# Gate and up of six inner tiles, second token half: seven block products of 256 columns instead of eight

### Which function is being tuned?

```python
h = ada_rms(x, time_emb, ln1_w, ln1_tw)
q, k, v = (h @ Wq.T), (h @ Wk.T), (h @ Wv.T)      # one k and v head
q, k = apply_rope(q, pos_ids), apply_rope(k, pos_ids)
x = res + softmax(q k / sqrt(32)) v @ Wo.T
res = x
h = ada_rms(x, time_emb, ln2_w, ln2_tw)
mlp = silu(h @ Wg.T) * (h @ Wu.T) @ Wd.T
return res + mlp
```

### Which lines change?

For six of the eight inner tiles of the second token half, two tiles of gate (or of up) are one 2x2 block matrix of weights: two tiles by two halves of the features. It is multiplied with a 2x2 block matrix of activations: two halves of the features by two column halves of 256 tokens. That took eight block products of 256 columns, issued as four of 512. Now seven products of 256 columns are made (the scheme of Strassen and Winograd). Four of the weight blocks and four of the activation blocks that enter are sums; GpSimd forms the sums of the weights and VectorE those of the activations, ScalarE and GpSimd cut them in two parts. The seven products lie in r_banks, y_bank and v_bank; ScalarE copies the first out, and VectorE joins them by seven additions for gate and seven for up. The lower tile of a pair comes first. For these tiles the cut of the activation moves from VectorE to ScalarE and GpSimd. Index q is one such group (even: gate, odd: up), p a pair of tiles; SEVENS = 3 pairs. The last two tiles stay as they were. ctx_n, h2 and square2 share memory with earlier buffers.

```diff
+        wsum_h, wsum_l = sb("wsum_h", [P, 2 * SEVENS - 1, WIDE], F32R), sb("wsum_l", [P, 2 * SEVENS - 1, WIDE], F32R)
+        sum_u = sb("sum_u", [P, 2, WIDE])
...
+        def place(n):
+            return n if n < IT else n - 2 * SEVENS
+        def tile_at(n):
+            return n % IT ^ 1 if IT <= n < IT + 2 * SEVENS else n % IT
+        def a_bank(q):
+            return r_banks[:, 2 * (q % 2), :]
+        def b_bank(q):
+            return r_banks[:, 2 * (q % 2) + 1, :]
+        def c_bank(q):
+            return (y_bank, v_bank)[q % 2]
...
+            def w_sum_block(q, j):
+                return [w[:, (j - 1) * P:j * P] for w in w_sum(q)]
+            def h2_block(k, n):
+                c = slice(HT + n * HQ, HT + (n + 1) * HQ)
+                return h2_h[:, k, c], h2_l[:, k, c]
+            def product(dst, w, t):
+                return three_pass(dst, w[0], w[1], t[0], t[1])
+            def product1(q):
+                if q < 2:
+                    pe.wait_ge((g_free, u_free)[q], IT - 1)
+                else:
+                    pe.wait_ge(c12_ready, q - 1)
+                product(a_bank(q)[:, left], w_block(q, 0, 0), h2_block(0, 0))
+            def product2(q):
+                if q < 2:
+                    pe.wait_ge((g_free, u_free)[q], IT)
+                else:
+                    pe.wait_ge(c11_ready, q - 1)
+                product(b_bank(q)[:, left], w_block(q, 1, 0), h2_block(1, 0))
+            def product6(q):
+                pe.wait_ge(tsuml_ready, 1)
+                pe.wait_ge(wsuml_ready, q + 1)
+                product(a_bank(q)[:, right], w_sum_block(q, 2), t_block(2)).then_inc(m6_done, 1)
+            def product7(q):
+                pe.wait_ge(tsuml_ready, 2)
+                product(b_bank(q)[:, right], w_sum_block(q, 3), t_block(3)).then_inc(m7_done, 1)
+            def product5(q):
+                if q < 2:
+                    pe.wait_ge(x2_late_ready, KT)
+                    pe.wait_ge(ln2_ready, 2)
+                else:
+                    pe.wait_ge(u4_ready, q - 1)
+                product(c_bank(q)[:, left], w_sum_block(q, 1), t_block(1))
+            def product4(q):
+                product(c_bank(q)[:, right], w_block(q, 1, 1), t_block(4)).then_inc(m4_done, 1)
+            def product3(q):
+                pe.wait_ge(u2_ready, q + 1)
+                product(a_bank(q)[:, left], w_sum_block(q, 4), h2_block(1, 1)).then_inc(m3_done, 1)
+            def seven_products(p):
+                qs = (2 * p, 2 * p + 1)
+                n = pair_start(p) - 2
+                pe.wait_ge(wl_ready, gate_chunk(2 * p) + 1)
+                if p == 0:
+                    down(0, n)
+                    pe.wait_ge(h2l_ready, 2 * KT)
+                    for q in qs:
+                        product1(q)
+                        product2(q)
+                    for q in qs:
+                        product6(q)
+                    for q in qs:
+                        product7(q)
+                else:
+                    for q in qs:
+                        product1(q)
+                        product6(q)
+                    for q in qs:
+                        product2(q)
+                        product7(q)
+                for q in qs:
+                    product5(q)
+                    product4(q)
+                if p >= 1:
+                    down(1, n - IT, IT - 2)
+                    for q in qs:
+                        product3(q)
+                    down(1, n - IT + 1, IT - 2)
+                else:
+                    down(0, n + 1)
+                    for q in qs:
+                        product3(q)
...
-            for n in range(2, 2 * IT):
+            for n in range(2, IT):
                 if n >= 3:
-                    gate_up(n // IT, n % IT)
-                h, i = (n - 2) // IT, (n - 2) % IT
-                down(h, i, IT if h == 0 else IT - 2)
+                    gate_up(0, n)
+                down(0, n - 2)
                 if n == 5:
                     sum_squares_cut()
+            for p in range(SEVENS):
+                seven_products(p)
+            for n in range(IT + 2 * SEVENS, 2 * IT):
+                gate_up(1, n % IT)
+                down(1, n % IT - 2, IT - 2)
...
+            def take_product1(q):
+                act_e.wait_ge(m6_done, q + 1)
+                if q >= 2:
+                    act_e.wait_ge((gatew_ready, actw_ready)[q % 2], q // 2 * 2)
+                copy(sum_x[q % 2][:, 0, left], a_bank(q)[:, left]).then_inc(m1_ready, 1)
+            def silu_lower(p):
+                if p == 0:
+                    act_e.wait_ge(u_free, IT)
+                else:
+                    act_e.wait_ge(actw_ready, 2 * p - 1)
+                act_e.wait_ge(c22_ready, 2 * p + 1)
+                act_e.wait_ge(c21_ready, 2 * p + 1)
+                nc.scalar.activation(gate[:, 1, :], sum_x[0][:, 1, :], ACT.Silu).then_inc(gatew_ready, 1)
+            def silu_upper(p):
+                if p >= 1:
+                    act_e.wait_ge(actw_ready, 2 * p)
+                act_e.wait_ge(c11_ready, 2 * p + 1)
+                act_e.wait_ge(c12_ready, 2 * p + 1)
+                nc.scalar.activation(gate[:, 0, :], sum_x[0][:, 0, :], ACT.Silu).then_inc(gatew_ready, 1)
+            def cut_act(n):
+                act_e.wait_ge(actw_ready, n - IT + 1)
+                act_e.wait_ge(down_done, n - 2)
+                copy(act_h[:, n % 3, :], act[:, 1 - n % 2, :]).then_inc(acth_ready, 1)
+            def cut_w_sum(q):
+                act_e.wait_ge(wsum_ready, q + 1)
+                copy(w_sum(q)[0], w_raw(q)).then_inc(wsumh_ready, 1)
+            def cut_t_sums():
+                act_e.wait_ge(tsum_ready, 2)
+                act_e.wait_ge(u_full, IT)
+                for k in range(KT):
+                    copy(h2_h[:, k, half(0)], t_raw[:, half(k)]).then_inc(tsumh_ready, 1)
...
+            for p in range(SEVENS):
+                n = pair_start(p)
+                if p >= 1:
+                    cut_act(n - 1)
+                take_product1(2 * p)
+                take_product1(2 * p + 1)
+                if p == 1:
+                    cut_w_sum(4)
+                    cut_w_sum(5)
+                silu_lower(p)
+                cut_act(n)
+                silu_upper(p)
+            cut_act(IT + 2 * SEVENS - 1)
+            for i in range(2 * SEVENS, IT):
+                silu(1, i)
...
+            def join2(q):
+                dve.wait_ge(m1_ready, q + 1)
+                ve.tensor_tensor(part(q, 0), a_bank(q)[:, right], sum_x[q % 2][:, 0, left], ALU.add).then_inc(u2_ready, 1)
+            def join3(q):
+                dve.wait_ge(m7_done, q + 1)
+                dve.wait_ge(u2_ready, q + 1)
+                ve.tensor_tensor(part(q, 1), b_bank(q)[:, right], part(q, 0), ALU.add).then_inc(u3_ready, 1)
+            def join11(q):
+                dve.wait_ge(m7_done, q + 1)
+                ve.tensor_tensor(sum_x[q % 2][:, 0, left], b_bank(q)[:, left], sum_x[q % 2][:, 0, left], ALU.add).then_inc(c11_ready, 1)
+            def joins_lower(q):
+                dve.wait_ge(u3_ready, q + 1)
+                if q >= 2:
+                    dve.wait_ge((gatew_ready, actw_ready)[q % 2], q // 2 * 2 - 1)
+                dve.wait_ge(m4_done, q + 1)
+                ve.tensor_tensor(sum_x[q % 2][:, 1, right], c_bank(q)[:, left], part(q, 1), ALU.add).then_inc(c22_ready, 1)
+                ve.tensor_tensor(sum_x[q % 2][:, 1, left], c_bank(q)[:, right], part(q, 1), ALU.add).then_inc(c21_ready, 1)
+                ve.tensor_tensor(part(q, 2), c_bank(q)[:, left], part(q, 0), ALU.add).then_inc(u4_ready, 1)
+            def join_upper(q):
+                dve.wait_ge(m3_done, q + 1)
+                dve.wait_ge(u4_ready, q + 1)
+                if q >= 2:
+                    dve.wait_ge((gatew_ready, actw_ready)[q % 2], q // 2 * 2)
+                ve.tensor_tensor(sum_x[q % 2][:, 0, right], a_bank(q)[:, left], part(q, 2), ALU.add).then_inc(c12_ready, 1)
+            def activate_lower(p):
+                dve.wait_ge(actl_ready, pair_start(p) - 1)
+                dve.wait_ge(gatew_ready, 2 * p + 1)
+                dve.wait_ge(c22_ready, 2 * p + 2)
+                dve.wait_ge(c21_ready, 2 * p + 2)
+                ve.tensor_tensor(act[:, 1, :], sum_x[1][:, 1, :], gate[:, 1, :], ALU.mult).then_inc(actw_ready, 1)
+            def activate_upper(p):
+                dve.wait_ge(actl_ready, pair_start(p))
+                dve.wait_ge(gatew_ready, 2 * p + 2)
+                dve.wait_ge(c11_ready, 2 * p + 2)
+                dve.wait_ge(c12_ready, 2 * p + 2)
+                ve.tensor_tensor(act[:, 0, :], sum_x[1][:, 0, :], gate[:, 0, :], ALU.mult).then_inc(actw_ready, 1)
+            def sum_h2():
+                dve.wait_ge(exp_done, B)
+                dve.wait_ge(s2_done, B)
+                dve.wait_ge(vl_done, B)
+                t = [t_raw[:, j * HQ:(j + 1) * HQ] for j in range(4)]
```

(174 more changed lines are left out.)

### Where does the old version spend its time?

The page is one execution under the profiler, slowest core; times in us unless marked ns, Lnnn a source line. Parts: engine busy times, 40 slices in busy tenths (PEclk is TensorE's granted clock), DMA queues, the critical chain, the costliest instruction groups (busy, mean ns, idle before and its releaser), DMA issues.

```text
span 120.1 us, 2251 instructions
## 1 busy us (share of the span) xinstructions
PE 115.5 (96%) x830; PEld 90.8 (76%) x830; DVE 76.1 (63%) x158; ACT 58.9 (49%) x114; POOL 49.5 (41%) x70
## 2 busy tenths in 40 slices
PE   6989999999999999999999999999999999999991
PEld 6967677877787664888888888888888888888880
DVE  1858977788975639399920695856566364256281
ACT  4378768887787778995040467752102202210200
POOL 1025788796767781999999900000000000000000
PEclk9999999999999999999999999999999999999998
DMA  2999993000000000000000000000004000000004
GB/s 58 244 255 338 396 389 125 0 0 5 8 0 0 0 8 0 0 0 5 0 0 0 0 0 0 0 0 0 5 0 175 0 0 0 0 3 0 0 5 175
DMA packets 5227, 6.59 MB, mean 55 GB/s; under 512 B 736, under 2 KB 3168, under 8 KB 5216
## 3 DMA queue, kind: packets, MB, share of 16 engines
q1 hardware_dynamic: 5072, 6.44, 15.9%
q10 hardware_dynamic: 144, 0.00, 0.1%
HBM read 5.40 MB, written 1.05 MB: 54 GB/s over the span
## 4 chain that ended last, share of the span: by engine, by line
PE 93%; DVE 2%; ACT 1%; issue 1%; POOL 1%; DVEq 0%; POOLq 0%
PE r_banks L237 12%; PE r_banks L236 12%; PE r_banks L235 12%; PE x_bank L237 7%; PE x_bank L235 7%; PE x_bank L236 7%; PE r_banks L321 4%; PE x_bank L293 4%; PE x_bank L362 3%; PE r_banks L248 3%; PE y_bank L304 3%; PE r_banks L336 3%; PE v_bank L362 2%; PE v_bank L254 2%; DVE top L751 1%
## 5 line engine op out<-in xcount | busy, mean ns | idle before, releaser
L787 DVE TENSOR_TENSOR act<-r_banks,gate 128x512 f32<-128x512 f32 x16 | 11.0, 688 | 25.0 <-PE r_banks L237 22.1
L603 ACT ACTIVATE gate<-r_banks 128x512 f32<-128x512 f32 x16 | 9.4, 598 | 29.9 <-PE r_banks L237 27.1
L237 PE MATMUL r_banks<-h_h,w_l 128*128 128x512 f32 x60 | 23.8, 397 | 0.0
L236 PE MATMUL r_banks<-h_l,w_h 128*128 128x512 f32 x60 | 23.7, 396 | 0.0
L235 PE MATMUL r_banks<-h_h,w_h 128*128 128x512 f32 x60 | 23.6, 393 | 0.0
L903 POOL TENSOR_TENSOR w_l<-w_s,w_h 128x512 fp32r<-128x512 f32 x12 | 16.5, 1396 | 2.6 <-DVE h_l L778 2.6
L791 DVE TENSOR_TENSOR act_l<-act,act_h 128x512 fp32r<-128x512 f32 x16 | 13.5, 841 | 0.6
L236 PEld LDWEIGHTS r_banks<-h_l,w_h 128*128 128x128 f32 x60 | 11.3, 188 | 2.8
L235 PEld LDWEIGHTS r_banks<-h_h,w_h 128*128 128x128 f32 x60 | 11.3, 188 | 2.7
L237 PEld LDWEIGHTS r_banks<-h_h,w_l 128*128 128x128 f32 x60 | 11.3, 188 | 2.6
L751 DVE TENSOR_REDUCE top<-r_banks 128x4 f32<-128x512 f32 (+1 forms) x15 | 10.2, 719 | 1.7 <-PE r_banks L321 0.7
(11 more groups left out here) (163 smaller groups left out, 217.9 us busy)
## 6 DMA issues: line engine op xcount, KB each, us to landing
w_s<-in_weights SPq DMA_DIRECT2D x13, 256.0 KB, 6.5
x<-in_x_t SPq DMA_DIRECT2D x3, 256.0 KB, 5.6
out_t<-x SPq DMA_DIRECT2D x3, 256.0 KB, 2.1
tw_s<-in_tw SPq DMA_DIRECT2D x2, 256.0 KB, 3.6
wqkv_s<-in_wqkv SPq DMA_DIRECT2D x2, 160.0 KB, 4.0
x<-in_x_t SPq DMA_DIRECT2D x2, 128.0 KB, 2.5
out_t<-x SPq DMA_DIRECT2D x2, 128.0 KB, 1.8
ident<-in_consts SPq DMA_DIRECT2D x1, 64.0 KB, 3.7
```

What stands on the lines that cost most here:

```text
L236: pe.matmul(dst, wh, xl, start=False, stop=False)
L237: return pe.matmul(dst, wl, xh, start=False, stop=last)
L603: nc.scalar.activation(gate[:, n % 2, :], r_banks[:, n % 2, :], ACT.Silu).then_inc(g_free, 1)
L787: ve.tensor_tensor(act[:, n % 2, :], r_banks[:, 2 + n % 2, :], gate[:, n % 2, :], ALU.mult).then_inc(u_free, 1)
```

### What were the times without the change?

| what | before |
|---|---|
| median time | 121.96 us |
| profiled execution, time / span | 122.01 us / 120.1 us |
| PE busy, share of the span | 115.5 us, 96% |
| DVE busy | 76.1 us, 63% |
| ACT busy | 58.9 us, 49% |
| POOL busy | 49.5 us, 41% |
| PE's share of the chain that ended last | 93% |
| DVE busy in 90 to 100 us and in 100 to 110 us | 4.84 us, 4.45 us |
| ACT busy in the same two stretches | 1.80 us, 1.20 us |
| POOL busy from 70 us on | 0.00 us |

### Faster or slower?

The kernel now needs 7.9% more time.

| | before | after |
|---|---|---|
| median time | 121.92 us (121.54 to 121.98, four executions) | 132.55 us (130.59 to 132.73, four executions) |
| ratio after to before | | 1.0792, 95% interval 1.0661 to 1.0923 |
| profiled execution, time / span | 122.01 / 120.1 us | 132.73 / 130.8 us |
| mean granted clock of TensorE | 0.997 | 0.961 |

The changed kernel is slower by 10.6 us by the medians, and by 7.9%, about 9.6 us, by the ratio. The executions differ by how long the clock of TensorE stays low: the one of 130.59 us has a mean granted clock of 0.987, the other three, that of 132.38 us among them, 0.961.

A forecast was written before the change was run, and what follows sets the result against it. VectorE's serial joins were to bound the loop and idle TensorE: terms from the down product ahead of the first pair to tile 6's gate sum to 29.4 us against 25.2, losing 4.2 us; forecast 126.2 us, range 124.5 to 128.0.

The forecast's parts named there:

- the joins: VectorE, each tile pair: fourteen joins of 128x256 and two multiplications take 7.9 us, against 7.84 us of TensorE work.
- lead-in: Ahead of the first pair's joins: down product 1.4 us, five products 1.8, hand-over and copy 0.7; together 3.9 us.
- Pair two: Second pair of inner tiles in the second token half, with its joins and silu wait on VectorE: 8.15 us.
- serial chain: VectorE in the loop: upper multiplication waits some 0.25 us for a silu, next pair's first join about 1.15 us.
- residual additions: Two additions, now inside the loop between the second and third pairs: 1.28 us, counted as 1.4 us.
- TensorE's relief: Second token half, six groups: 21 narrow matmuls (2.52 us) replace 12 wide ones (2.80 us) per group, 1.7 us saved.
- hand-over between pairs: Next pair's first join waits until ScalarE cut the upper activation (0.60) and copied product 1 (0.4): about 1.15 us.
- pair one: First pair of inner tiles in the second token half, with its joins and silu wait on VectorE: 8.15 us.
- hop: Wait between the second pair and the third pair's first join, for ScalarE's cut and copy: 1.15 us.
- pair three to its first upper join: Third pair's stretch up to its first upper join, the last term before the gate of tile 6: 6.7 us.

### Why was the prediction wrong?

The change made the kernel slower, as forecast, but 126.2 us were forecast (124.5 to 128.0) and 132.55 measured, and the time went elsewhere.

**The main cause.** The time went to the sums of weight and activation blocks, above all to those of the weights on GpSimd, and not to the joins. With both kinds of sums left out and all products and joins kept, the kernel took 121.96 us, a ratio of 1.0015 to before. With the weight sums alone left out it took 122.76 us. With GpSimd making them but nobody waiting for them and no cuts of them on ScalarE it took 128.25 us, a ratio of 1.0591 against 1.0081 without them: most of their cost is what GpSimd's instructions do to VectorE, and through VectorE's lag to TensorE and its clock. Neither GpSimd's work nor ScalarE's new cuts had a term in the prediction's sum.

**The step that failed: the lead-in of 3.9 us.** For the stretch from the down product ahead of the first pair to the first join the prediction counted a down product, five products and a copy, and let every operand be there. Measured, the first join came 11.1 us after that product could have begun (80.5 to 91.6 us). The 7.2 us more are 4.4 of waiting and 2.8 of low clock. TensorE waited 4.4 us for the cut activation of tile 6, because VectorE first made the four activation sums, and because its operations with two inputs in SBUF ran beside GpSimd's instructions, an addition at 1.49 us in place of 0.42 and the cut at 1.63 in place of 0.69. The wait was 1.4 us with the weight sums left out, 2.1 with the activation sums left out and 0.3 with neither kind made. The prediction also passed over that the new order takes away the gate and up that stood ahead of this down product and hid 2.8 us of VectorE's lag.

**The clock had no term.** The idle 4.4 us were followed by 6.1 us at a granted clock of 0.50, in which TensorE's work took 2.8 us longer. With the wait filled by seventeen added matmuls the clock stayed at 1.00 there, and of two profiled executions the time fell from 132.73 to 130.43 us.

**Pair two: 8.15 us forecast, 9.5 measured.** The forecast counted fourteen joins, two multiplications and 0.25 us of waiting for a silu. But ScalarE's queue has the two cuts of the third pair's weight sums ahead of the silu of the second pair. The last cut waited for GpSimd until 103.65 us, the silu began at 104.19, VectorE's multiplication at 104.89, just behind an instruction of GpSimd, and took 1.75 us in place of 0.68. TensorE waited 2.6 us for it, and the clock fell again, for some 1.5 us more. With the third pair's weight sums left out the kernel took 127.7 us and this wait was gone. It was gone as well where GpSimd made all the sums but ScalarE did not cut them and nothing waited for them.

**The joins: their serial chain is there, but it is shorter and costs nothing.** Fourteen joins and two multiplications were put at 7.9 us, at 0.46 us for a join. They start 0.33 us apart: few of them wait for the one just ahead, and the next begins before the record of the last has ended. From the first join to the end of the upper multiplication it was 6.9 us with no sums made. That the joins bound the loop and cost the time, as the prediction had it, does not hold: with all of them in place and no sums the kernel is as fast as before. The rows of before could have told: two residual additions of 0.69 us took 1.28 together.

**What held.** TensorE's relief: 1.7 us, by a pitch of 0.12 us, which came out so at the full clock. The hand-over between pairs, 1.15 us forecast, was 0.97 of idle VectorE. With the sums out of the way relief and waits cancel, and the time is that of before. The kernel became slower for another reason than the one forecast, so that the direction came out right by luck.

In sum, from the down product to the gate of tile 6, forecast and measured: lead-in 3.9 and 11.1, pair one 8.15 and 7.0, residual additions 1.4 and 1.15, pair two 8.15 and 9.5, hop 1.15 and 1.0, pair three to its first upper join 6.7 and 6.0, and 0.6 at the end that was not counted: 29.4 and 36.4 us, against 25.2 before. Two of the terms were too long by 1.9 us together (pair one and pair three), which hid a part of the miss. The profiled execution had reached that point 0.5 us earlier than before, which gives the 10.7 us between the spans.

### What carries over to other kernels?

Fewer multiplied columns were worth their pitch and no more (here 1.7 us of 122), while the sums that bought them needed a place in the queues of three engines: price each new operation by what stands behind it in program order, also on engines that look idle. Ahead of a loop that TensorE enters without slack, keep from running together VectorE operations with two inputs in SBUF and GpSimd operations that read SBUF. A gap in TensorE of some microseconds costs its length and can cost again by the clock: behind the gaps of 4.4 and 2.6 us TensorE's work took over 4 us longer in the profiled execution.

### What did the hardware show beyond the forecast?

VectorE and GpSimd hold each other up whole instructions at a time, not by a share. In the changed kernel:

```profile
85.55 0.78 DVE L998 CAST act_h<-act 128x512 fp32r<-128x512 f32 x1
...
103.06 0.41 DVE L1023 TENSOR_TENSOR rstd<-v_bank,tw_s 128x256 f32<-128x256 f32 x1
...
104.83 1.26 POOL L1255 TENSOR_TENSOR wsum_l<-sum_inv,wsum_h 128x512 fp32r<-128x512 f32 x1
104.89 1.75 DVE L1037 TENSOR_TENSOR act<-sum_u,gate 128x512 f32<-128x512 f32 x1 [1.42 <-ACT gate L767]
```

The multiplication, both inputs in SBUF, starts 0.06 us after GpSimd's subtraction and ends 0.55 us after it (106.64 and 106.09): it stood nearly the whole of the other's time and then ran. GpSimd pays too: its addition at 98.04 us, begun during VectorE's multiplication (97.53, 1.09 us), took 0.91 us in place of 0.46. The join at 103.06, one input in PSUM, overlaps a GpSimd addition (103.16 to 103.62) and keeps its 0.41 us. The Trainium skill, "SBUF — State Buffer", "Who interferes with whom", has the same rule: a VectorE instruction with two SBUF inputs and a GpSimd instruction that reads SBUF exclude each other for the whole instruction, and one with at most one SBUF input goes free, outside VectorE's modes that use two ports. The rows agree, with 1.75 against 0.68 us and 0.41 against 0.41. One input in SBUF alone did not make an operation free here: the cast at 85.55, beside GpSimd's cuts of the activation sums (82.92 to 86.04), took 0.78 us in place of 0.43.

The clock did not fall after every gap of the same length. In the kernel without activation sums, whose waits are 2.06 and 2.58 us in its profile, one execution kept a mean granted clock of 1.00 and took 126.88 us, one had 0.986 and took 127.95, and two had 0.973 and took 129.2. What decides between them was not tried. Without weight sums, with waits of 1.4 and 1.0 us, all ten executions kept 0.998 or more.
